# Splitting the input loads of a fused convolution block between two issuing engines

**Trace summary.** How to read it: one execution, slowest core, us unless ns; L and a number is a source line. 1 busy time by engine, 2 the same in 40 slices (tenths; PEclk the granted TensorE clock), 3 DMA queues, 4 the chain that set the end, 5 groups by cost and what they waited for, 6 DMA issues and landing times.

```text
span 156.7 us, 1731 instructions; the slowest of 8 cores (155.5 to 156.7 us)
## 1 busy us (share of the span) xinstructions
PE 128.4 (82%) x528; PEld 53.9 (34%) x528; DVE 132.0 (84%) x172; ACT 127.0 (81%) x172; POOL 8.0 (5%) x30
## 2 busy tenths in 40 slices
PE   6261857998999999999999998999995959999500
PEld 2010322333434434344445333345342525543200
DVE  1539579999999999999999999999999999991500
ACT  3014188999999999999999999999998976999300
POOL 4284000000000000000000000000000000000000
PEclk9999999999999999999999999999999987999985
DMA  5899999999999999999999999999999597999994
GB/s 77 250 325 317 323 327 330 343 360 319 330 338 339 330 362 333 347 330 336 331 379 411 341 348 347 354 351 340 352 354 336 242 390 306 413 352 345 349 354 163
DMA packets 7353, 51.61 MB, mean 329 GB/s; under 512 B 816, under 2 KB 944, under 8 KB 5552
## 3 DMA queue, kind: packets, MB, share of 16 engines
q1 hardware_dynamic: 7344, 51.50, 95.8%
HBM read 25.81 MB, written 25.69 MB: 329 GB/s over the span
## 4 chain that ended last, share of the span: by engine, by line
DVE 54%; issue 16%; DMA 9%; PE 8%; ACT 6%; SPq 1%; DVEq 0%
DVE s_sb L414 52%; DMA x_sb<-x 9%; PE ps L484 6%; ACT ps L338 2%; DVE s_sb L402 2%; ACT x_sb L344 2%; PE ps L471 2%; ACT s_sb L328 1%; ACT r_sb L317 1%; SPq L231 1%; DVE x_sb L450 0%; SPq L241 0%; DVEq L421 0%
## 5 line engine op out<-in xcount | busy, mean ns | idle before, releaser
L414 DVE SCALAR_TENSOR_TENSOR s_sb<-r_sb,const_sb,s_sb 128x770 f32<-128x770 f32 (+7 forms) x144 | 123.2, 919 | 4.3 <-ACT r_sb L317 2.3
L484 PE MATMUL ps<-s_sb,w_sb 128*128 128x392 f32 x256 | 98.0, 519 | 8.9 <-DVE s_sb L414 4.2
L484 PEld LDWEIGHTS ps<-s_sb,w_sb 128*128 128x128 f32 x256 | 45.1, 192 | 61.9 <-ACT ps L338 23.4
L338 ACT ACTIVATE ps<-x_sb,work_sb 128x784 f32<-128x784 f32 (+1 forms) x72 | 64.6, 899 | 0.0
L344 ACT ACTIVATE x_sb<-ps 128x784 f32<-128x784 f32 (+1 forms) x68 | 53.6, 816 | 3.2 <-PE ps L484 3.2
L471 PE MATMUL ps<-x_sb,const_sb 128*32 128x392 f32 x256 | 27.4, 544 | 8.6 <-DMA x_sb<-x 8.6
L317 ACT ACTIVATE r_sb<-ps,work_sb 128x784 f32<-128x784 f32 (+1 forms) x18 | 17.5, 974 | 13.8 <-PE ps L471 13.7
L471 PEld LDWEIGHTS ps<-x_sb,const_sb 128*32 128x32 f32 x256 | 6.8, 114 | 26.7 <-issue 17.1
L328 ACT ACTIVATE s_sb<-r_sb,work_sb,const_sb 128x784 f32<-128x784 f32 (+1 forms) x11 | 11.4, 1033 | 0.1
L402 DVE TENSOR_SCALAR s_sb<-r_sb,const_sb,work_sb 128x784 f32<-128x784 f32 (+1 forms) x7 | 4.4, 634 | 4.0 <-ACT r_sb L317 4.0
L450 DVE TENSOR_SCALAR x_sb<-ps 128x392 f32<-128x392 f32 x4 | 2.3, 566 | 3.8 <-PE ps L484 3.7
(11 more groups left out here) (29 smaller groups left out, 6.4 us busy)
## 6 DMA issues: line engine op xcount, KB each, us to landing
out<-x_sb SPq DMA_DIRECT2D x32, 784.0 KB, 10.5
x_sb<-x SPq DMA_DIRECT2D x14, 1568.0 KB, 40.7
x_sb<-x SPq DMA_DIRECT2D x4, 784.0 KB, 25.9
const_sb<-consts SPq DMA_DIRECT2D x1, 117.5 KB, 2.3
```

Source lines behind the costliest of these rows:

```text
L338: nc.scalar.activation(pair(t), by_bank(on_chip(c, k, k + 1)), ACT.Identity, bias=bias4[:, k:k + 1]).then_inc(seeded, 1)
L414: nc.vector.scalar_tensor_tensor(dst, rows(r_rows(lo + dr, hi + dr), dc), tap_column(dr, dc), dst, ALU.mult, ALU.add).then_inc(done, 1)
L484: last = nc.tensor.matmul(bank(t, h), w2_sb[:, k * P:(k + 1) * P], s_rows(top, top + HALF_ROWS), start=False, stop=True, skip_group_check= ...
```

**Timings so far.**

- time, median of 3 runs: 157.56 us (157.45 to 157.93)
- span of the profiled execution, slowest core: 156.7 us (all cores: 155.5 to 156.7)
- TensorE busy: 128.4 us (82%)
- VectorE busy: 132.0 us (84%)
- ScalarE busy: 127.0 us (81%)
- transfers: 51.61 MB, mean 329 GB/s
- ScalarE idle ahead of its writes of results (L344), until TensorE: 3.2 us
- load of a full chunk: 1,568 KB, 40.7 us from issue to landing (median)
- chain that ended last: VectorE 54%, DMA 9%, TensorE 8%, ScalarE 6%

**Task.**

```python
h = group_conv1x1(x, w1, b1)          # 8 groups, 512 -> 128 channels
h = relu(bn(h, bn1...))
h = channel_shuffle(h, 8)
h = bn(depthwise3x3(h, dw_w, dw_b), bn2...)
h = bn(h, bn3...)
h = bn(group_conv1x1(h, w2, b2), bn4...)   # 128 -> 512 channels
return relu(x + h)
```

**Modification.** ScalarE issues the loads of seven odd chunks, 3 to 15, in its own instruction stream, ahead of its first output of chunk 2 (the turn `("r", 2)`). SyncE leaves these out of its loop and issues the constants, the other eleven loads and all stores as before. Sizes, places and the semaphores that the loads signal are the same.

```diff
+LOADED_BY_ACT = [3, 5, 7, 9, 11, 13, 15]
+ACT_LOADS_BEFORE = 2
...
             for c in range(N_CHUNKS):
+                if c in LOADED_BY_ACT:
+                    continue
                 if c == N_CHUNKS - 1:
                     sp.wait_ge(w2_ready, 1)
                 load(c)
...
                 if ahead[0] == "x":
                     seed(t + SEEDS_AHEAD, ahead[1])
+                if (kind, n) == ("r", ACT_LOADS_BEFORE):
+                    for c in LOADED_BY_ACT:
+                        act.dma_start(on_chip(c), dram(x, c)).then_inc(loaded[c], 16)
                 if kind == "r":
                     relu_r(t, n)
```

**After the run.** The edit cost 2.3% of the run time.

| | before | with the change |
|---|---|---|
| time, median | 157.69 us | 161.26 us |
| ratio to before, same chip (95% interval) | | 1.0228 (1.0210 to 1.0245) |
| span of the profiled execution | 156.7 us | 159.2 us (its own time: 160.97 us) |
| VectorE idle ahead of the taps (line 414 before, 423 after) | 4.3 us | 12.2 us |
| end of VectorE's last result | 147.92 us | 155.07 us |

The execution profiled before was not the one of the median, and the time holds 1.7 to 1.8 us more than the span in every kernel profiled since; so the spans differ by 2.5 us and the medians by 3.6. One of the six executions with the change took 167.86 us, at a granted TensorE clock of 0.83 to 0.88 on the cores of one die, and the ratio leaves it out.

The account below looks back on a forecast made before the run. VectorE and ScalarE were taken as both nearly full; VectorE loses 1 to 1.5 us on chunk 3, moving the computation's end at 147.34 us, and the stores behind it, by 1 to 2 us: 158.8 us, range 156.6 to 162.0.

Parts of the forecast that it names:

- The seven issues fit ScalarE's gap, or nearly: ScalarE before its first output of chunk 2: seven issues take 2.9 to 4.8 us, against 4.63 us of idle time.
- Chunk 3 and chunk 4 share the engines and both land at about 26 us: Loads after chunk 2 lands at 16.06 us: chunk 4 is already queued, chunk 3 shares with it, both land about 26.
- Convolution and output add 2.5 us: From chunk 3's landing to its output: 2.5 us more, so chunk 3 is usable at about 28.5 to 29 us.
- VectorE wants chunk 3 at 27.58 us: VectorE ahead of chunk 3: it wants the chunk at 27.58 us and so loses 1 to 1.5 us.
- The odd chunks after it are late too, but have slack: Later odd chunks: late by the same 4.9 us, but the slack ahead of VectorE has grown to more than that.
- ScalarE's waits near the end, 3.2 us, take up most of its slip: ScalarE slips about 4 us; its 3.2 us of waits for the second convolution near the end take up most.
- The end of the stores moves with the end of the computation: End of the kernel: the computation's end at 147.34 us moves by 1 to 2 us, and the stores with it.
- Rival: two queues read faster: Loads: two queues together outpace one, stores start earlier, backlog shrinks, about 156.5 us; chance of faster by over 0.3%: 0.2.

**Why the prediction had the direction right and the size too small.**

The prediction was 158.8 us, 1.2 us more than before; measured were 161.26 us and a ratio of 1.0228, so 3.6 us. Main cause, as measured: chunk 3's load, issued by ScalarE at 13.9 us behind loads already queued by SyncE, landed at about 28.8 us, TensorE could start on it at 28.85 instead of 22.46 us, and VectorE, which sets the pace, stood still for 7.2 us. With chunk 3 alone put on ScalarE's queue the kernel took 161.3 us (ratio 1.018); with chunk 3 alone given back to SyncE and the other six left, the ratio was 1.0044; with one queue and chunk 3 merely issued two places later it was 1.0236.

- *The seven issues fit ScalarE's gap, or nearly.* Right: they took 4.12 us and ended 0.35 us after TensorE had finished chunk 2 on the slowest core. That cost nothing, as VectorE then waited for chunk 3.
- *Chunk 3 and chunk 4 share the engines and both land at about 26 us.* This is the step that failed, and the largest term. Half of the bandwidth for chunk 3 was right once its queue moved, but the forecast let it share from the moment chunk 2 had landed. In the trace the second queue moved one packet from 14 to 18 us; chunk 4 used that time and landed at 20.4 us, and chunk 3 then shared mostly with chunk 6 and landed at 28.8. Counted from TensorE's start on chunk 2, chunk 3 came 14.06 us later, where 9.9 were forecast: 4.1 us. By the trace (an estimate) some 3.2 us of it are the start at 18 instead of 14.8 us, and the rest a transfer of 10.8 instead of 9.8 us. No run issued chunk 3 earlier on ScalarE's queue, which would have separated late start and sharing.
- *Convolution and output add 2.5 us.* They took 2.84 + 1.00 us and the hand-over, 3.9 us, so 1.4 us more. The kernel before had the number: its chunk 2 landed at 16.06 us and the output began at 19.00. After a wait for its data, TensorE needs 2.84 us for the sixteen matmuls, not 1.52.
- *VectorE wants chunk 3 at 27.58 us.* That was the next piece of the chain of waits, and one tap ahead of it already reads chunk 3. The work that needs no chunk 3 began at 21.18 us before and lasts 5.43 us, so VectorE wanted it at 26.6: 1.0 us. The three terms make 6.5 us; with the 0.9 to 1.4 us forecast, that is 7.4 to 7.9 us where 7.2 were measured. Not forecast was the 0.8 us that VectorE then waited for ScalarE's centre tap. Both waits, less the 1.0 us by which VectorE began on chunk 2 earlier than before, make 7.1 us; the last result came 7.15 us later.
- *The odd chunks after it are late too, but have slack.* Right: with the change no long wait of VectorE follows that for chunk 3. How thin the slack is for chunk 4 shows where chunk 3 went back to SyncE: VectorE then waited 2.4 us for chunk 4.
- *ScalarE's waits near the end, 3.2 us, take up most of its slip.* Wrong: they were still 2.8 us with the change. The delay went through to the last result.
- *The end of the stores moves with the end of the computation.* Wrong, and it hid part of the first three errors. VectorE's last result came 7.15 us later and the span grew by 2.5 us, since the time from that result to the end fell from 8.8 to 4.1 us: before, four stores were still in line behind it, with the change one. Passed on in full, 7.15 us would have been twice the 3.6 us by which the medians differ (an estimate, as spans and medians are not of the same executions).
- *Rival: two queues read faster.* Not seen. From the landing of chunk 2 to that of the last load it took 66.7 us before and 66.4 with the change, and from 45 to 75 us the engines moved 343 and 340 GB/s. The Trainium skill, in DMA: Bandwidth & Descriptors, section Issuing engines are not separate DMA queues, says that transfers from different issuing engines run on the same 16 DMA engines and that issuing from several saves sequencer time only; these numbers agree.

**What to carry to other kernels.**

A queue holds an order of need. Moving every other load to a second queue makes a load that is needed next share the bandwidth with one that is needed later, and a load issued to the second queue while the first is busy may start late: here chunk 3 landed 8.4 us behind chunk 4, which is needed after it, and just ahead of chunk 6. Compare its landing with the moment at which the busiest engine runs out of work. That moment is read from the first instruction that needs the data, not from the next piece of the chain of waits. Where transfers stand in line at the end, a delay of the computation is partly absorbed by them, here 4.7 us of 7.15, and what lies beyond passes through nearly in full, here 1.6 us of 1.86.

**What the runs showed of the hardware.**

- ScalarE's queue, given 1,568 KB loads at 13.86 us while SyncE's queue held eight issued loads that had not landed, moved one packet in the four microseconds from 14 to 18 us, then half of all. On the other cores it moved none to eight packets in that time, of 102 to 122. With only one load on it, none moved before 18 us. What holds it back was not tried.
- The sixteen 128x392 matmuls on a chunk take 2.84 us (862 ns each) after TensorE waited 2.7 us or more for a load, and 1.52 us (492 ns each) on the slowest cores after waits of at most 0.65 us; on one core before a chunk took 2.46 us. The profile's granted clock does not go with it: for chunk 2 it was 1.00 (2.4 GHz) in the kernel before and with the change, for chunk 3 1.00 in both kernels with one queue and chunk 3 later and 0.50 (1.2 GHz) with the change, and the 2.84 us are the same. The cause is open.
- With the change, TensorE did nothing from 22 to 28.8 us; the granted clock fell to 0.60 and 0.50, and was back at 1.00 from 34 us. With chunk 3 two places later TensorE waited 7.33 us on the slowest core, and the clock stayed at 1.00 there.

The windows of the kernel with the change, and below them one of the kernel with chunk 3 two places later (columns: stretch, its length, busy time and instructions of TensorE, weight load, VectorE, ScalarE and GpSimd, granted clock, DMA share, GB/s):

```profile
25.00:28.80 3.80, 0.00 (x0) 0.00 (x0) 0.64 (x1) 0.00 (x0) 0.00 (x0) 0.50 1.02 350
28.80:31.70 2.90, 2.85 (x17) 0.67 (x17) 0.00 (x0) 0.00 (x0) 0.00 (x0) 0.50 0.99 337
```

```profile
30.50:33.50 3.00, 2.94 (x17) 0.77 (x18) 0.00 (x0) 0.03 (x1) 0.00 (x0) 1.00 0.98 335
```
